# The convolution constants move ahead of x on the sync queue, half of x to ScalarE's queue, with nine first fillers

## The chip, the cores and the metric

The kernel runs on all 8 cores of one Trainium2 chip, one launch, with no traffic between the cores. Each core does 8 of the 64 rows of x. The metric is the device time of the slowest core in microseconds, the median of several executions.

## The reference

Each row of x holds two channels of 4096 samples. A convolutional front end turns it into 128 tokens of 64 features, and two transformer layers follow.

```python
h = jnp.stack([x[:, :D // 2], x[:, D // 2:]], axis=1)                                   # (64, 2, 4096)
h = _maxpool(jax.nn.relu(_bn(_conv1d(h, w1, b1, 1, 1), g1, be1, m1, v1)), 8)            # (64, 16, 512)
h = _maxpool(jax.nn.relu(_bn(_conv1d(h, w2, b2, 1, 1), g2, be2, m2, v2)), 4)            # (64, 64, 128)
h = _self_attn(h, wq, bq, wk, bk, wv, bv, gamma)
h = _bn(_conv1d(h, w3, b3, 2, 1), g3, be3, m3, v3)
...
h = h + attention with normalised keys and values (layer 0)
h = h + attention with rotary positions and a router over 8 SwiGLU experts, best two (layer 0)
h = h + causal attention with relu in place of softmax (layer 1)
h = h + a router over 8 GELU experts, best two (layer 1)
```

`_bn` is (x - m) * g / sqrt(v + 1e-5) + be. The change touches the loads ahead of the first line with `_conv1d` and nothing of what is computed.

## The kernel before

The program is written out by hand for each engine: SP, GpSimd (POOL), TensorE (PE), ScalarE (ACT) and VectorE (DVE), with semaphores between them. After the first convolution the eight rows of a core run as two streams of four, and tables of digits (`ORDER`) say in which order each engine takes steps of the two streams. Ahead of the streams stands a part that is common to both, and the change lies in it.

**Loads.** All weights come in seven packs. `conv` (128 rows x 303 floats, 151.5 KB) holds `w1t`, the first convolution's weights, and the scales and variances of both batch norms; the others are `conv2`, `tok`, `const`, `att`, `moe0` and `moe1`. The profile cuts digits from names, so `pack_conv` there stands for both `conv` (ScalarE's queue, 151.5 KB) and `conv2` (SP's queue, 384 KB). x is laid out beforehand as 48 rows (3 taps x 8 batch rows x 2 channels), cut along its length into four pieces of 1024 columns, 192 KB each. Piece n goes to partitions 0 to 47 (n = 0, 1) or 64 to 111 (n = 2, 3) of the buffer `xs`, which the profile calls `xw`; pieces 0 and 2 are the first columns of the two halves, 1 and 3 the last. `QUARTERS = (0, 2, 1, 3)` is the order of their loads. SP issues the four pieces and then the other six packs (lines 425 to 431 of the program), ScalarE issues `conv` as its first instruction (line 960). Each piece and each pack has a semaphore of its own.

**The fold.** When `conv` is in, ScalarE takes the square roots of the variances (L965, L967), VectorE the reciprocal (L1121), the product with the scale (L1123) and the scaled weights `w1s` (L1125). GpSimd makes the bias columns, waits for `conv2`, and writes the scaled weights of the second convolution (L480).

**The first convolution.** TensorE first runs `WARM_UP` = 12 matmuls of zeros (L616), which need no load: they serve only to keep the engine at work, and are called fillers here. Then it waits for `w1s` and computes eight matmuls of 512 columns (L624) that alternate between the halves: n = 0, 2, 4, 6 on the lower rows, n = 1, 3, 5, 7 on the upper ones. Every fourth column block has a wait on a piece of x:

```python
for n in range(NCH):                                  # NCH = 8
    half, at = n % 2, n // 2
    if at % 2 == 0:
        pe.wait_ge(x_in[2 * half + at // 2], 16)
```

So the first matmul waits for piece 0, the second for piece 2, the fifth for piece 1 and the sixth for piece 3. Each goes to a PSUM bank of its own, and VectorE reduces each bank by a max over 8 columns (L1132). Behind the eight matmuls TensorE runs `WARM_ON` = 10 more fillers (L629). The rectified result, half from ScalarE (L972) and half from VectorE (L1137), is the input of the second convolution (L669), which waits for all eight reductions and for L480's weights.

Of the kernel before, what the change touches and what calls it, by code (L numbers as in the profile page):

```python
# [26 lines left out]
B = B_ALL // CORES  # L27
# [4 lines left out]
HALF = D_IN // 2  # L32
TAPS = 3
# [20 lines left out]
NCH = HALF // 512  # L54
QUARTERS = (0, 2, 1, 3)

WARM_UP, WARM_ON = 12, 10
EPS = 1e-05
EPS_RMS = 1e-06
BIG = 3e38  # L60
# [43 lines left out]
def weave(order, *streams):  # L104

    for stream in streams:
        next(stream)  # L110
    for n in order:
        next(streams[int(n)], None)
    assert all(next(stream, "done") == "done" for stream in streams)
# [34 lines left out]
def build(nc, xtaps, srcs, out):  # L148
    ctx = ExitStack()
    with ctx:  # L150
# [3 lines left out]
        def sem(name):  # L154
            return ctx.enter_context(nc.semaphore(name))
# [22 lines left out]
        W, packs = {}, {}  # L178
        for name in PACKS:
            t = sb(f"pack_{name}", [128, width(name)])  # L180
            packs[name] = t
            at = 0
# [3 lines left out]
        landed = {name: sem(f"landed_{name}") for name in PACKS}  # L186
# [7 lines left out]
        xs = xw[:, 0:HALF // 2]  # L194
# [126 lines left out]
        x_in = [sem(f"x_in{n}") for n in range(4)]  # L321
# [100 lines left out]
        @block.sync  # L422
        def _(sp):
            def load(name):
                sp.dma_start(packs[name][:, :], srcs[name]).then_inc(landed[name], 16)

            for n in QUARTERS:
                r, at = 64 * (n // 2), HALF // 4 * (n % 2)
                sp.dma_start(xs[r:r + TAPS * 2 * B, at:at + HALF // 4], xtaps[n]).then_inc(x_in[n], 16)
            for name in ("conv2", "tok", "const", "att", "moe0", "moe1"):  # L430
                load(name)

            def store(u):
                for q in range(0, HB, 2):
                    yield

                    if q < POOLED:
                        sp.wait_ge(pooled[u], q + 2)
                    else:
                        sp.wait_ge(fin_ready[u], q + 2 - POOLED)  # L440
                    first = u * HB + q // 2
                    sp.dma_start(ov[:, first:first + PR + 1:PR, :], fin[u][:, q:q + 2, :]).then_inc(out_stored, 16)

            weave(ORDER["sync"], store(0), store(1))
            sp.wait_ge(out_stored, B // 2 * 16)
# [510 lines left out]

        @block.scalar
        def _(act):

            act.dma_start(packs["conv"][:, :], srcs["conv"]).then_inc(landed["conv"], 16)  # L960
            act.wait_ge(eps_ready, 1)

            A.activation(table_in[:, :], eps[:, :], ACT.Sqrt)
# [684 lines left out]
```

## Time and profile before

| | us |
|---|---|
| median of 3 runs (lowest, highest) | 159.6 (159.56, 160.56) |
| the profiled execution | 159.45 |
| its span on the slowest core, core 3 | 157.7 |
| spans of the eight cores | 155.9 to 157.7 |
| PE busy, DVE busy, ACT busy, POOL busy (core 3) | 144.4, 116.7, 62.9, 54.1 |

The span runs from a core's first to its last instruction. The times inside the profile count from the start of the span. PE's busy time includes the fillers.

### The profile page before, as it was taken

What the parts mean: (1) busy time and instruction counts of PE and PEld (TensorE: products, weight loads), DVE (VectorE), ACT (ScalarE), POOL (GpSimd) and SP (SyncE); (2) the same over time, 40 slices, a digit from 0 to 9 for tenths busy, and PEclk for the clock granted to TensorE, in tenths of its full rate; (3) what the DMA queues carried; (4) which work ended last, traced back from release to release, by engine and by line L of the source; (5) the groups of instructions that cost most, each with busy time, mean ns of one, the idle gap of its engine ahead of it and who ended that gap; (6) DMA issues with size and microseconds to landing.
All of it is one profiled execution on the core that took longest, in us unless ns stands there. A gap on an engine that the chain in (4) does not pass through costs nothing.

```text
span 157.7 us, 2530 instructions; the slowest of 8 cores (155.9 to 157.7 us)
## 1 busy us (share of the span) xinstructions
PE 144.4 (92%) x896; PEld 106.0 (67%) x896; DVE 116.7 (74%) x310; ACT 62.9 (40%) x141; POOL 54.1 (34%) x100
## 2 busy tenths in 40 slices
PE   6798999977699969999999999999999989999970
PEld 2233537643267726878668777899999967689970
DVE  0384467799977769854749887769889697878984
ACT  3110295632112655745175646550002222199800
POOL 4371437225188570002580000000400736503672
PEclk9999999999999999999999999999999999999997
DMA  4999940000000000000000000000000000000002
GB/s 112 184 375 325 329 165 4 0 0 2 0 4 0 2 2 0 0 0 4 0 0 0 0 2 4 0 0 4 0 0 0 4 0 0 2 0 4 0 0 67
DMA packets 2364, 6.29 MB, mean 40 GB/s; under 512 B 1264, under 2 KB 1392, under 8 KB 2096
## 3 DMA queue, kind: packets, MB, share of 16 engines
q1 hardware_dynamic: 2208, 5.98, 12.9%
q10 hardware_dynamic: 144, 0.16, 0.3%
q8 instruction: 7, 0.11, 0.3%
q14 instruction: 5, 0.04, 0.1%
HBM read 5.87 MB, written 0.26 MB: 39 GB/s over the span
## 4 chain that ended last, share of the span: by engine, by line
PE 69%; DVE 20%; DMA 3%; ACT 3%; issue 3%; DVEq 0%
PE PS L843 13%; PE PS L865 8%; PE PS L656 8%; PE PS L862 5%; PE PS L806 4%; PE PS L951 4%; DMA pack_conv<-conv 3%; PE PS L785 3%; DVE h1raw L1132 3%; PE PS L936 3%; PE PS L669 3%; PE PS L646 2%; PE PS L759 2%; PE PS L795 2%; DVE hidden L1246 2%
## 5 line engine op out<-in xcount | busy, mean ns | idle before, releaser
L656 PE MATMUL PS<-zeros 128*128 128x512 bf16 x106 | 28.5, 379 | 0.0
L843 PE MATMUL PS<-FT,w13h 128*128 128x512 f32 x44 | 17.9, 407 | 0.0
L843 PE MATMUL PS<-FT,w13l 128*128 128x512 f32 x44 | 17.2, 391 | 0.0
L1430 DVE TENSOR_TENSOR hidden<-PS,gates 128x512 f32<-128x512 f32 x22 | 14.5, 686 | 3.5 <-ACT gates L1073 3.2
L865 PEld LDWEIGHTS PS<-pack_moe,hidden 128*128 128x128 f32 x128 | 17.0, 191 | 0.0
L865 PE MATMUL PS<-pack_moe,hidden 128*128 128x64 f32 x128 | 16.9, 265 | 0.0
L587 POOL TENSOR_TENSOR rstd<-var,neg_half 128x2 f32<-128x2 f32 x4 | 2.8, 701 | 38.6 <-DVE var L1176 38.6
L1073 ACT ACTIVATE gates<-PS 128x512 f32<-128x512 f32 x22 | 12.3, 599 | 9.1 <-PE PS L843 7.9
L656 PEld LDWEIGHTS PS<-zeros 128*128 128x128 bf16 x106 | 10.2, 102 | 7.0 <-issue 1.2
L1230 DVE TENSOR_TENSOR combined<-PS,WT 128x512 f32<-128x512 f32 x16 | 11.0, 688 | 3.2 <-PE PS L865 2.4
L862 PE MATMUL PS<-pack_moe,hidden 128*128 128x192 f32 (+1 forms) x48 | 12.0, 331 | 0.0
L843 PEld LDWEIGHTS PS<-FT,w13h 128*128 128x128 f32 x44 | 8.3, 188 | 2.6 <-ACT gates L1073 0.6
L1237 DVE TENSOR_REDUCE H<-combined 128x64 f32<-128x576 f32 x8 | 9.2, 1147 | 0.2
L843 PEld LDWEIGHTS PS<-FT,w13l 128*128 128x128 f32 x44 | 8.3, 188 | 1.4
L1390 DVE TENSOR_REDUCE nmx<-PS 128x4 f32<-128x512 f32 x8 | 5.5, 689 | 5.0 <-PE PS L785 5.0
L527 POOL TENSOR_TENSOR combined<-combined 128x256 f32<-128x256 f32 (+2 forms) x12 | 5.9, 502 | 9.2 <-DVE combined L1230 8.8
L951 PEld LDWEIGHTS PS<-pack_moe,hidden 128*128 128x128 f32 x64 | 8.5, 192 | 0.3
L951 PE MATMUL PS<-pack_moe,hidden 128*128 128x128 f32 x64 | 8.4, 274 | 0.0
L785 PE MATMUL PS<-hidden,ublk 128*128 128x512 f32 x16 | 8.2, 591 | 0.0
L806 PEld LDWEIGHTS PS<-va,hidden 128*128 128x128 f32 x64 | 7.8, 192 | 0.5 <-issue 0.5
L1049 ACT ACTIVATE hidden<-hidden 128x512 f32<-128x512 f32 x8 | 5.0, 630 | 7.7 <-DVE hidden L1394 7.6
L806 PE MATMUL PS<-va,hidden 128*128 128x17 f32 x64 | 7.7, 254 | 0.0
(223 smaller groups left out, 313.1 us busy)
## 6 DMA issues: line engine op xcount, KB each, us to landing
pack_moe<-moe SPq DMA_DIRECT2D x1, 1952.0 KB, 17.8
pack_att<-att SPq DMA_DIRECT2D x1, 1034.5 KB, 12.2
xw<-xtaps SPq DMA_DIRECT2D x4, 192.0 KB, 5.7
pack_const<-const SPq DMA_DIRECT2D x1, 546.0 KB, 9.3
pack_moe<-moe SPq DMA_DIRECT2D x1, 512.0 KB, 18.5
pack_tok<-tok SPq DMA_DIRECT2D x1, 386.0 KB, 7.6
pack_conv<-conv SPq DMA_DIRECT2D x1, 384.0 KB, 6.8
out<-hidden SPq DMA_DIRECT2D x4, 64.0 KB, 1.7
```

What stands on the lines that cost most here:

```text
L527: c.mark(P.tensor_tensor(tmp[u][:, q, 0:n, :], tmp[u][:, q, 0:n, :], tmp[u][:, q, n:2 * n, :], ALU.add))
L656: T.matmul(bank(u, n), zeros[:, 0:128], zeros[:, :], start=True, stop=True)
L785: T.matmul(o, ublk[u][:, t // 2, t % 2, :], kblk[u][:, t // 2, :, :], start=False, stop=True)\
L806: ins = T.matmul(bank(u, 0)[:, at:at + VW], pT[s % 2][u][:, h, :], va[u][:, s, h // (NH // NKV), :], start=True, stop=True)
L843: ins = T.matmul(bank(u, k % 3), w[:, j, n, :].bitcast(F32R), FT[u][:, :, :].bitcast(F32R), start=(m == 0), stop=(m == 1))
L862: T.matmul(o[:, es[0] * C:(es[-1] + 1) * C], hh[u][:, NE + t, q * NT:(q + 1) * NT], w2r[:, t, 0:len(es) * C], start=True, stop=False)
L865: ins = T.matmul(o[:, e * C:(e + 1) * C], hh[u][:, e, q * NT:(q + 1) * NT], w2[:, e, :], start=False, stop=(e == es[-1]))
L951: ins = T.matmul(o[:, j * 128:(j + 1) * 128], gg[u][:, j, q * NT:(q + 1) * NT], gw2[:, j, :], start=False, stop=(j == NK - 1))
L1073: A.activation(sa[j % 3][u][:, :], bank(u, 2 * j % 3), ACT.Silu).then_inc(act_ready[u], 1)
L1230: V.tensor_tensor(tmp[u][:, q, 0:NE, :], o.rearrange("p (e c) -> p e c", e=NE), WT[k - 1][u][:, q, :].unsqueeze(2).broadcast_to([128, NE, ...
L1237: return V.tensor_reduce(out=dst[:, q, :], in_=tmp[u][:, q, :, :].rearrange("p e c -> p c e"), axis=AX, op=ALU.add)
L1430: V.tensor_tensor(hh[u][:, j, :], bank(u, (2 * j + 1) % 3), sa[j % 3][u][:, :], ALU.mult)\
```

## The change

The load of the `conv` pack goes from ScalarE's queue to the front of SP's. Pieces 0 and 2 of x follow it on SP; pieces 1 and 3 are issued by ScalarE, as its first two instructions. The six other packs follow on SP as before. The number of first fillers goes from 12 to 9. Waits and semaphores stay as they are.

```diff
-WARM_UP, WARM_ON = 12, 10
+WARM_UP, WARM_ON = 9, 10
...
             def load(name):
                 sp.dma_start(packs[name][:, :], srcs[name]).then_inc(landed[name], 16)
 
-            for n in QUARTERS:
+            load("conv")
+            for n in QUARTERS[:2]:
                 r, at = 64 * (n // 2), HALF // 4 * (n % 2)
                 sp.dma_start(xs[r:r + TAPS * 2 * B, at:at + HALF // 4], xtaps[n]).then_inc(x_in[n], 16)
             for name in ("conv2", "tok", "const", "att", "moe0", "moe1"):
                 load(name)
...
         @block.scalar
         def _(act):
-
-            act.dma_start(packs["conv"][:, :], srcs["conv"]).then_inc(landed["conv"], 16)
+            for n in QUARTERS[2:]:
+                r, at = 64 * (n // 2), HALF // 4 * (n % 2)
+                act.dma_start(xs[r:r + TAPS * 2 * B, at:at + HALF // 4], xtaps[n]).then_inc(x_in[n], 16)
             act.wait_ge(eps_ready, 1)
```

On SP, the whole list of loads before; `xw<-xtaps` are the pieces of x, `x4` that four stand in a row:

```order
L429 DMA xw<-xtaps 48x1024 x4
L425 DMA pack_conv2<-conv2 128x768
L425 DMA pack_tok<-tok 128x772
L425 DMA pack_const<-const 128x1092
L425 DMA pack_att<-att 128x2069
```

And after:

```order
L425 DMA pack_conv<-conv 128x303
L430 DMA xw<-xtaps 48x1024 x2
L425 DMA pack_conv2<-conv2 128x768
L425 DMA pack_tok<-tok 128x772
L425 DMA pack_const<-const 128x1092
L425 DMA pack_att<-att 128x2069
```

The constants stand first, two pieces of x are gone, and conv2 is the fourth load instead of the fifth.

On ScalarE, its first rows before:

```order
L960 DMA pack_conv<-conv 128x303
L963 ACT_TABLE_LOAD
L963 ACTIVATE table_in<-eps 128x1
L965 ACTIVATE sroot<-pack_conv,eps 128x80
L967 ACTIVATE scol0<-pack_conv,eps 128x3
```

And after:

```order
L962 DMA xw<-xtaps 48x1024 x2
L965 ACT_TABLE_LOAD
L965 ACTIVATE table_in<-eps 128x1
L967 ACTIVATE sroot<-pack_conv,eps 128x80
L969 ACTIVATE scol0<-pack_conv,eps 128x3
```

Two issues stand ahead of the table load where one stood, and the square root now waits for a load that SP issued. On TensorE the first row, L616, goes from x12 to x9 and nothing else moves.

## Rows read from the trace of the kernel before

**Rows 1.** The page's head and the spans of cores 0, 1 and 3.

```profile
span 157.7 us, 2530 instructions; the slowest of 8 cores (155.9 to 157.7 us)
...
core 0: 156.5 us, clock 0.998
core 1: 157.4 us, clock 0.997
...
core 3: 157.7 us, clock 0.994
```

**Rows 2.** Chain of waits of core 3 to 24 us: start us, us, what.

```profile
0.74 5.22 DMA pack_conv<-conv
...
6.87 0.30 DVE w1s L1125
...
7.22 1.18 PE PS L624 x4
8.40 2.63 DVE h1raw L1132 x5
...
11.38 1.89 DVE h1raw L1132 x3
...
13.90 2.87 PE PS L669 x12
```

**Rows 3.** Timeline to 14 us, the eight reductions, cores 0, 1, 3 in turn.

```profile
7.25 4.88 DVE L1132 TENSOR_REDUCE h1raw<-PS 128x64 f32<-128x512 f32 x8 [1.18 <-PE PS L624]
...
7.74 4.88 DVE L1132 TENSOR_REDUCE h1raw<-PS 128x64 f32<-128x512 f32 x8 [0.75 <-PE PS L624]
...
8.38 4.88 DVE L1132 TENSOR_REDUCE h1raw<-PS 128x64 f32<-128x512 f32 x8 [0.75 <-PE PS L624]
```

**Rows 4.** Timeline of core 3 to 14 us: first issues and ScalarE.

```profile
0.74 0.41 ACTq L960 DMA_DIRECT2D pack_conv<-conv  x1
...
0.74 1.77 SPq L429 DMA_DIRECT2D xw<-xtaps  x4
...
1.17 1.28 ACT L963 ACT_TABLE_LOAD   x1 [1.17 <-PEq L1638]
...
5.98 0.36 ACT L965 ACTIVATE sroot<-pack_conv,eps 128x80 f32<-128x80 f32 x1 [3.31 <-DMA pack_conv<-conv]
```

**Rows 5.** Loads of x: core 3's first two; then cores 3, 0, 1.

```profile
DMA to landing us min/median/max: 4.2/4.8/5.4
...
DMA to landing us min/median/max: 4.2/5.7/6.4
...
DMA to landing us min/median/max: 3.2/5.2/6.5
...
DMA to landing us min/median/max: 4.0/5.4/6.3
```

**Rows 6.** Stretches of core 3: engines' busy us, clock, DMA share, GB/s.

```profile
4.00:5.00 1.00, 1.00 (x3) 0.30 (x2) 0.00 (x0) 0.00 (x0) 0.00 (x0) 1.00 1.12 155
...
7.00:8.00 1.00, 0.78 (x4) 0.49 (x6) 0.63 (x2) 0.00 (x0) 0.84 (x4) 1.00 0.99 202
8.00:9.00 1.00, 1.00 (x6) 0.39 (x4) 0.62 (x2) 0.00 (x0) 0.67 (x3) 1.00 1.00 373
```

**Rows 7.** Timeline to 14 us, first fillers, cores 1, 3, 5 in turn.

```profile
1.19 5.29 PE L616 MATMUL PS<-zeros 128*128 128x512 bf16 x12 [1.19 <-DVE zeros L1111]
...
1.19 4.86 PE L616 MATMUL PS<-zeros 128*128 128x512 bf16 x12 [1.19 <-DVE zeros L1111]
...
1.19 4.11 PE L616 MATMUL PS<-zeros 128*128 128x512 bf16 x12 [1.19 <-DVE zeros L1111]
```

**Rows 8.** Timeline of core 0 to 14 us: fillers and first convolution.

```profile
1.19 4.96 PE L616 MATMUL PS<-zeros 128*128 128x512 bf16 x12 [1.19 <-DVE zeros L1111]
...
6.09 4.52 PE L624 MATMUL PS<-xw,w1s 48*128 48x512 f32 x16
```

**Rows 9.** Timeline of core 3 to 14 us, GpSimd's scaled weights for conv2.

```profile
9.47 1.80 POOL L480 TENSOR_TENSOR xw<-pack_conv,srowg 128x768 f32<-128x768 f32 x1 [0.72 <-DMA pack_conv<-conv]
```

## Prediction

> **What bounds the kernel now.** The profiled execution took 159.45 us, its slowest core spanned 157.7 us, so 1.75 us lie around the span; the median of the three timed runs is 159.6 us, 0.15 above, so a change of the span is added to 159.6 [rows 1]. The change touches the first ten microseconds only, so I read the chain of waits of the slowest core, core 3, from its start [rows 2]. The reader is to see three links: the landing of the convolution constants at 5.96 us (issued at 0.74, 5.22 us under way), the fold into w1s that ends at 7.17 us and releases the first convolution matmul at 7.22 us, and then VectorE: eight max reductions from 8.38 us. Row and reduction together say that a matmul's first result is 1.16 us behind the start of PE (7.22 to 8.38), and that eight reductions take 4.88 us without a gap, 0.61 us each [rows 2, 3]. They end at 13.26 us, and conv2 starts at 13.90 us.
>
> What follows is the same on every core: span minus the end of the eighth reduction is 144.4 us on core 0 (156.5 - 12.13), 144.8 on core 1 (157.4 - 12.62) and 144.4 on core 3 (157.7 - 13.26) [rows 1, 3]. So the question is when the eighth reduction ends on the slowest core.
>
> **The loads before.** The conv constants are alone on ScalarE's queue; SP issues the four loads of x at 0.74 us and then every 0.45 us, in the order in which the matmuls need them: numbers 0 and 2 (the two halves' first columns, for the first two matmuls), then 1 and 3 (for matmuls 5 and 6) [rows 4]. On core 3 the first two landed 4.2 and 5.4 us after their issues, at about 4.9 and 6.6 us; the last of four at about 2.1 + 6.4 = 8.5 us. On core 0 the last landed at 2.1 + 6.5 = 8.6, on core 1 at 2.1 + 6.3 = 8.4 us [rows 5]. The stretch is limited by the transfers: the DMA engines are fully busy from 4 to 9 us, but move 155 to 202 GB/s while the x loads run and 373 GB/s at 8 to 9 us, when the 128-row packs have begun [rows 6]. At some 190 GB/s a load of x (192 KB) costs about 1 us, and a byte that goes first delays every other one.
>
> **Part 1: the constants go first on SP.** They keep their issue at 0.74 us. Before, they stood beside loads 0 and 2; now they stand ahead of load 0 on one queue and beside load 1 on the other. No row shows this arrangement. The bound from one side is load 0, the first transfer of SP's queue before: 192 KB landed at about 4.9 us, so the smaller 151.5 KB land no later than that, 1.0 us earlier than now; from the other side nothing but the transfer beside them has changed, so they could land at 5.96 as now. I take 4.9 us: w1s is then ready at 4.9 + 1.2 = 6.1 us. As an isolated edit this would be worth 1.0 us of core 3's chain.
>
> **Part 2: loads 0 and 2 behind it, 1 and 3 on ScalarE's queue.** This is the term that decides. The first matmul needs load 0, the second load 2, and matmuls run in order. Load 0 is now issued at 1.18 and load 2 at 1.63 us, one slot (0.45 us) later than before, and the two loads that are needed last are issued at 0.74 and 1.15 us. Two queues that share the engines in turn would carry 0 beside 1 and then 2 beside 3: load 2 finishes with the last. The bytes ahead of the last are those of before (151.5 + 4 x 192 KB), so it lands when the last x load landed before: 8.4 to 8.6 us instead of 6.6 [rows 5]. If SP's queue were served first, load 2 would land behind the constants and load 0, and as those three were the first to land before as well, at 6.6 us, the lower bound; I take 8.5 us, because the sharing is what a transfer from the other queue did here (the constants, issued together with load 0, landed 1 us after it, between loads 0 and 2) [rows 2, 5].
>
> The Trainium skill says in DMA: Bandwidth & Descriptors, section "Issuing engines are not separate DMA queues", that DMAs issued by different engines run on the same 16 engines and interleave, and that issuing from several only saves the issue time. By that rule the second queue buys two issues (0.9 us of SP's time) and load 2 is no longer protected by its place; the trace agrees as far as it goes, since the queue of the constants was interleaved with SP's.
>
> The sum for the end of the eighth reduction: load 2 at 8.5, first result 1.16 behind it, seven reductions of 0.61 (4.27): 13.93 us. The first reduction (load 0 lands by 7 us) lies in the shadow of that wait. With the last landings of rows 5: core 0: 8.6 + 5.43 + 144.4 = 158.4; core 1: 8.4 + 5.43 + 144.8 = 158.6; core 3: 8.5 + 5.43 + 144.4 = 158.3 us. The slowest is at about 158.5 against 157.7: plus 0.8 us. Where now the faster cores have 1.2 us in hand, all of them end together. The break-even for core 3 is load 2 at 13.26 - 5.43 = 7.83 us.
>
> **Part 3: three fillers fewer.** Twelve 512-column fillers run from 1.19 us; one costs 0.43 us while TensorE is at its lower level, 1.2 GHz (512 columns in 0.43 us), and half that at 2.4 GHz (the granted clock is printed as 1.00 from 4 us on in these stretches although the spacing is that of the lower level, so I go by the spacing [rows 6, 7]). Nine end at about 5.1 us. On core 0 the twelve end at 6.15 us, just ahead of the first convolution matmul, and so would stand before earlier constants [rows 8]; without the cut, a matmul at 6.1 us would still just fit behind them (6.05 on core 3, 6.5 on core 1) [rows 7]. With load 2 at 8.5 us neither count delays anything: the cut is worth 0, at most 0.4 us on core 1 if the loads came early.
>
> **Other edits.** ScalarE issues two loads instead of one, so its table load starts 0.43 us later, at 1.6, and ends at 2.9 us; it then waits for the constants, as now (3.31 us of waiting) [rows 4]: 0. SP issues conv2 one slot (0.45 us) earlier; GpSimd takes it up at 9.47 us and needs 1.8 us, until 11.3, while conv2 starts at 13.9: covered by 2.6 us, and worth 0 even if the pack came 1 us later [rows 9]. tok, const and att follow by the same slot, behind the same bytes. Sum: 159.6 + 0.8 = 160.4 us; with core spans read to 0.1 us I forecast 160.3.
>
> **Rival A, slower: the clock does not rise in time.** The place is PE's gap between the ninth filler and the second matmul, 5.1 to 8.5 us, filled by one matmul alone. Before, core 5's fillers took 4.11 us in all, core 3's 4.86 and core 1's 5.29 [rows 7]. At 0.43 us apiece twelve take 5.1 and some latency, so on core 1 none ran at the upper level, on core 3 the last two ((5.29 - 4.86) / 0.215), on core 5 five. So most cores would have left the lower level after the ninth filler, during work that is now cut, with a gap behind it. If a core stays at 1.2 GHz, a convolution matmul (two passes) takes 0.86 us, more than a reduction of 0.61, and PE sets the pace: seven of them from 8.5 us. The clock rose after 3.0 us of continuous fillers on core 5 (seven slow ones) and not within 5.1 us on core 1; counted from 8.5 us that is 11.5 to 13.6. Taking 13.6, six matmuls are done, the seventh ends at about 14.1, the ten fillers of WARM_ON take 2.2, and conv2 starts at 16.3 instead of 13.9: 2.4 us, 162.0; at 11.5 us it is 15.2 and 160.9, and if it stayed low through the ten fillers as well, 8.5 + 7 x 0.86 + 4.3 = 18.8, 164.5. I price it 161.8. It decides as soon as one core of eight is caught, since the slowest counts. Against it: that one matmul and nine fillers may be work enough.
>
> **Rival B, faster: load 2 is early.** Loads to rows 0 to 47 and to rows 64 to 111 move at half the rate of 128-row packs [rows 6]; if they are limited by where they write, load 3 (the upper rows) beside load 0 (the lower rows) costs nothing, and load 2 lands near 7.3 us: eighth reduction at 12.7, minus 0.5. If SP's queue wins outright, load 2 lands at 6.6 to 7.0: 12.0 to 12.4, minus 0.9 to 1.2. So 158.4 to 159.1 us. The Trainium skill (SBUF — State Buffer, section "Can I just issue two DMAs to hit both halves?") says that two concurrent DMAs, at partition 0 and at partition 64, gained only 6% over one. That speaks against the first form; no run here has shown it.
>
> **Rival C, no effect:** load 2 near 7.8 us, the gain of the constants and the loss of the load in balance, 159.6 us.
>
> **Chances.** Forecast 0.45 (160.0 to 161.0, from load 2 at 8.2 to 8.9 and the spread of the cores), A 0.25 (160.9 to 164.5, most of it over 161.2), B 0.18, C 0.12. The range 158.6 to 162.3 leaves out a tenth at either end: the best form of B, and A's tail. About 1% (1.6 us) is what a measurement of this kernel can tell from no change. Faster by over 1% (below 158.0) needs more than B gives: 0.04. Slower by over 1% (above 161.2) is most of A and a little of the forecast: 0.25. The rest, 0.71, is within 1%.
>
> **What would show it.** In the profile after: the constants land by 4.9 us on the slowest core; PE's second matmul waits for a DMA of xw until 8.3 to 8.6; the first reduction is followed by an idle stretch of VectorE that a PE row ends; the eighth ends near 13.9. Rival A shows in convolution matmuls 0.86 us apart and a late conv2; B in no wait for xw and an end by 12.7. I am wrong in kind if load 2 lands before 7.8 us, or if the span moves without the eighth reduction.

## The result: 164.4 us, slower by 2.9%

| | before | after |
|---|---|---|
| median of 4 runs each (lowest, highest), us | 159.58 (159.28, 160.56) | 164.4 (164.06, 164.5) |
| ratio of after to before | | 1.0287, 95% interval 1.024 to 1.0334 |
| the profiled execution, us | 159.45 | 164.06 |
| slowest core, span in us | core 3, 157.7 | core 2, 162.3 |

The forecast of 160.3 us was wrong, and the time lies outside its range of 158.6 to 162.3. Rival A came, near the worst form that the prediction had priced: 164.5 us, with conv2 at 18.8 us.

Ratios and intervals, here and below, leave out executions more than 1.5% above the fastest of their kernel (below, two of six and two of twelve of a variant, in which single cores stood out, and one of the kernel before, 177.59 us, in which two cores of one die took over 175 us), while the medians take in every execution.

The spans of the eight cores come first; core 0, 2, 5 and 6 of the kernel after:

```profile
core 0: 160.0 us, clock 1.000
...
core 2: 162.3 us, clock 0.965
...
core 5: 162.2 us, clock 0.964
core 6: 159.4 us, clock 0.988
```

The two slow cores stand on different dies, and in the four executions the cores above 162 us are 2 and 5; 1, 3 and 4; 4 and 5; 0, 3, 4 and 6. So it is not one core or one die, and it changes from execution to execution. Before, core 3 had 157.7 us at a clock of 0.994 [rows 1].

Next the chain of waits of core 2 to 24 us (start us, us, what), which answers to [rows 2]:

```profile
1.19 5.65 DMA xw<-xtaps
...
6.97 8.13 PE PS L625 x16
15.10 3.59 PE PS L630 x10
18.70 2.83 PE PS L670 x12
```

Where VectorE's reductions were the link from 8.4 to 13.3 us, there is now TensorE alone: sixteen passes of the first convolution (two for each matmul) for 8.13 us, ten fillers, and conv2 at 18.6 instead of 13.90. The rest of the program is as long as before: 162.3 - 18.6 = 143.7 against 157.7 - 13.9 = 143.8 us. So all that was lost was lost ahead of conv2.

The timeline of the same core (start us, busy us; L617, L625, L630, L670, L967 and L1134 are before's L616, L624, L629, L669, L965 and L1132) answers to [rows 3, 4, 7]:

```profile
1.19 3.54 PE L617 MATMUL PS<-zeros 128*128 128x512 bf16 x9 [1.19 <-DVE zeros L1113]
...
5.12 0.36 ACT L967 ACTIVATE sroot<-pack_conv,eps 128x80 f32<-128x80 f32 x1 [1.97 <-DMA pack_conv<-conv]
...
7.91 0.70 PEld L625 LDWEIGHTS PS<-xw,w1s 48*128 48x128 f32 x4 [0.67 <-DMA xw<-xtaps]
...
8.52 0.69 DVE L1134 TENSOR_REDUCE h1raw<-PS 128x64 f32<-128x512 f32 x1 [1.75 <-PE PS L625]
...
10.02 1.29 DVE L1134 TENSOR_REDUCE h1raw<-PS 128x64 f32<-128x512 f32 x2 [0.81 <-PE PS L625]
...
11.73 1.29 DVE L1134 TENSOR_REDUCE h1raw<-PS 128x64 f32<-128x512 f32 x2 [0.42 <-PE PS L625]
...
15.14 0.69 DVE L1134 TENSOR_REDUCE h1raw<-PS 128x64 f32<-128x512 f32 x1 [0.42 <-PE PS L625]
...
18.62 1.56 PE L670 MATMUL PS<-h,xw 64*128 64x512 f32 x6
```

The eight reductions, one unbroken row before, now come in pairs with 0.42 us of waiting for PE between them: a pair starts 1.71 us behind the last (10.02, 11.73), so a convolution matmul takes 0.85 us. That is the lower level, 1.2 GHz. Piece 2 landed at 7.91 us, within 0.1 us of the break-even of 7.83 that the prediction gave for core 3, so the lateness of piece 2 by itself costs this core next to nothing: the prediction's own sum gives the end of the eighth reduction as 7.91 + 5.43 = 13.34 us. It ended at 15.14 + 0.69 = 15.83, and from there to conv2 it took 2.8 us where it had been 0.6, since the ten fillers behind the convolution run late and most of them at the lower level too (3.66 us instead of 2.33). The level costs the 4.7 us.

When the level fell is read from the stretches of core 2 (engines' busy us with counts for PE, PEld, DVE, ACT, POOL; granted clock; DMA share; GB/s):

```profile
4.00:5.00 1.00, 0.73 (x3) 0.10 (x1) 0.00 (x0) 0.00 (x0) 0.00 (x0) 1.00 1.09 246
5.00:6.00 1.00, 0.00 (x0) 0.00 (x0) 0.43 (x2) 0.55 (x2) 0.25 (x1) 1.00 1.03 174
6.00:7.00 1.00, 0.03 (x1) 0.06 (x1) 0.76 (x2) 0.00 (x0) 0.92 (x3) 1.00 1.01 240
7.00:8.00 1.00, 1.00 (x3) 0.33 (x4) 0.00 (x0) 0.00 (x0) 0.74 (x4) 0.76 0.95 271
8.00:9.00 1.00, 1.00 (x4) 0.69 (x5) 0.48 (x1) 0.00 (x0) 0.03 (x1) 0.50 1.13 357
...
14.00:16.00 2.00, 2.00 (x5) 0.42 (x4) 1.54 (x4) 0.00 (x0) 0.00 (x0) 0.50 0.99 320
16.00:18.00 2.00, 2.00 (x7) 0.72 (x6) 0.22 (x1) 0.00 (x0) 0.98 (x3) 0.56 1.04 363
18.00:20.00 2.00, 2.00 (x10) 0.79 (x9) 0.00 (x0) 0.00 (x0) 0.72 (x3) 1.00 0.93 336
```

Nine fillers took 3.54 us here, where a core that stays at the lower level takes 4.02; the 0.48 us are two fillers at half their time, so the core had reached 2.4 GHz by about 4.3 us. Then TensorE had nothing from 4.7 to 6.97 us, one matmul, and the wait for piece 2. A mean of 0.76 in the second from 7 us is full level to about 7.5 us and half behind it; 0.56 from 16 to 18 puts the return at about 17.8. From 7.91 us on TensorE is busy in every stretch, and it stayed at half its clock all the same.

The other cores show two milder forms, and core 5 is like core 2. Cores 4, 6 and 7 fell later and came back sooner, as in core 4's stretches:

```profile
9.00:10.00 1.00, 1.00 (x6) 0.47 (x4) 0.29 (x1) 0.00 (x0) 0.78 (x1) 0.62 1.02 361
10.00:12.00 2.00, 2.00 (x6) 0.69 (x4) 1.58 (x3) 0.00 (x0) 1.52 (x3) 0.50 1.01 357
12.00:14.00 2.00, 2.00 (x8) 0.68 (x5) 1.74 (x4) 0.51 (x1) 0.53 (x2) 0.84 0.96 306
```

Split in the same way, that is a fall at 9.2 and a return at 12.6 us; conv2 starts at 16.0, the span is 159.5. Cores 0, 1 and 3 had not risen when the convolution began. Their matmuls stand at the slow spacing until about 13 us, as core 0's rows show:

```profile
1.19 4.02 PE L617 MATMUL PS<-zeros 128*128 128x512 bf16 x9 [1.19 <-DVE zeros L1113]
...
6.63 7.52 PE L625 MATMUL PS<-xw,w1s 48*128 48x512 f32 x16 [1.41 <-DMA xw<-xtaps]
...
16.35 4.13 PE L670 MATMUL PS<-h,xw 64*128 64x512 f32 x18
```

Its mean clock is printed as 1.000, the best of all, for a core that is 3.5 us slower than before (160.0 against 156.5): the printed clock does not show the lower level at the start of an execution, and only the spacing of the matmuls does.

### The profile page after: what moved, and what is told of

It reads as the page before. It is cut to its first block, busy times and chain, and to the rows that moved or that the text cites. A ratio compares the mean times of both kernels' runs of the same rounds, so it can differ in the third digit from the quotient of the medians.

```text
span 162.3 us, 2524 instructions; the slowest of 8 cores (159.4 to 162.3 us)
## 1 busy us (share of the span) xinstructions
PE 148.6 (92%) x893; PEld 107.9 (67%) x893; DVE 116.4 (72%) x310; ACT 62.8 (39%) x141; POOL 53.8 (33%) x100
## 4 chain that ended last, share of the span: by engine, by line
PE 74%; DVE 16%; DMA 3%; ACT 3%; issue 2%; SPq 0%; DVEq 0%
PE PS L844 13%; PE PS L866 8%; PE PS L657 7%; PE PS L625 5%; PE PS L863 5%; PE PS L807 4%; PE PS L952 4%; DMA xw<-xtaps 3%; PE PS L786 3%; PE PS L937 2%; PE PS L670 2%; PE PS L647 2%; PE PS L630 2%; PE PS L760 2%; PE PS L796 2%
## 5 line engine op out<-in xcount | busy, mean ns | idle before, releaser
L625 PE MATMUL PS<-xw,w1s 48*128 48x512 f32 x16 | 8.1, 1039 | 2.2 <-DMA xw<-xtaps 2.2
## 6 DMA issues: line engine op xcount, KB each, us to landing
pack_moe<-moe SPq DMA_DIRECT2D x1, 512.0 KB, 18.8
```

The costliest lines, as they stand in the source:

```text
L625: T.matmul(PS[:, column(n), :], w1s[r, :], xs[r, at * 512:(at + 1) * 512], start=True, stop=True)\
```

## The experiments

The theories that they were to tell apart, numbered as in the first expectations: TensorE's clock is lost in the gap that the new loads leave between the fillers and the second matmul, where it has one matmul to do (Theory 1, "thin work" there); it is lost by the cut of the fillers alone (Theory 2); or the clock hardly matters and the late loads cost it all (Theory 3).

### Loads as in the change, twelve fillers

```diff
-WARM_UP, WARM_ON = 9, 10
+WARM_UP, WARM_ON = 12, 10
```

> The new order of loads with twelve first fillers (the cut of fillers undone). Theory 1, thin work: the clock is lost because between the fillers and the second convolution matmul (piece 2 of x, 7.9 to 8.4 us) TensorE has one matmul only; three more fillers shorten that gap from 3.2 to 2 us, so some cores keep 2.4 GHz and the slowest need not: 161 to 163.5 us. Theory 2, the cut alone did it: with twelve fillers the clock is as before and only the late piece 2 is left, 160.3 us. Theory 3, the clock hardly matters and the loads cost it all: 164.4 us as with nine.

Measured: four executions of 164.42, 159.94, 164.66 and 164.46 us, median 164.44; the kernel before had 159.35 (15 runs, 159.02 to 159.89). No interval is given, since the scatter of these executions is the effect itself. In the one at 159.94 every core spanned 157.4 to 158.1 us. In the others 3 or 4 of the eight cores stood at 159.5 or more, 10 of 32 in all, against 29 of 32 in the changed kernel. The profiled execution holds both kinds. Timeline of core 5, span 157.7:

```profile
1.19 4.24 PE L617 MATMUL PS<-zeros 128*128 128x512 bf16 x12 [1.19 <-DVE zeros L1113]
...
7.89 3.70 PE L625 MATMUL PS<-xw,w1s 48*128 48x512 f32 x14 [0.18 <-DMA xw<-xtaps]
...
9.05 4.28 DVE L1134 TENSOR_REDUCE h1raw<-PS 128x64 f32<-128x512 f32 x7 [0.61 <-PE PS L625]
...
13.98 4.56 PE L670 MATMUL PS<-h,xw 64*128 64x512 f32 x20
```

Two of its stretches (columns as above):

```profile
7.00:8.00 1.00, 0.82 (x4) 0.11 (x3) 0.25 (x1) 0.00 (x0) 0.56 (x3) 1.00 0.93 292
8.00:9.00 1.00, 1.00 (x6) 0.53 (x8) 0.44 (x1) 0.00 (x0) 0.02 (x1) 1.00 1.06 386
```

And of core 6, span 162.6:

```profile
1.19 4.35 PE L617 MATMUL PS<-zeros 128*128 128x512 bf16 x12 [1.19 <-DVE zeros L1113]
...
8.37 7.19 PE L625 MATMUL PS<-xw,w1s 48*128 48x512 f32 x14 [0.20 <-DMA xw<-xtaps]
...
19.02 1.56 PE L670 MATMUL PS<-h,xw 64*128 64x512 f32 x6
```

```profile
7.00:8.00 1.00, 1.00 (x2) 0.24 (x2) 0.00 (x0) 0.00 (x0) 0.74 (x4) 0.92 0.99 230
8.00:9.00 1.00, 0.80 (x3) 0.51 (x4) 0.69 (x1) 0.00 (x0) 0.00 (x0) 0.50 1.02 346
```

Same kernel, same execution, same die, fillers within 0.11 us of each other, second matmuls 0.5 us apart: fourteen passes take 3.70 or 7.19 us, and the granted clock is 1.00 on the one and 0.50 on the other from 8 to 9 us. So the order of loads alone can take the level away, with all twelve fillers in place, and it did in three executions of four, where it cost as much as the whole change (164.44 against 164.4 us). That is Theory 3's number, and above Theory 1's 161 to 163.5, but not for Theory 3's reason: the late piece without the loss of the level costs 159.94 - 159.35 = 0.6 us, read from the one execution that has it. Theory 2, the cut alone, is ruled out by the same three executions.

### Loads as before, nine fillers

```diff
-WARM_UP, WARM_ON = 12, 10
+WARM_UP, WARM_ON = 9, 10
```

> The kernel before with nine first fillers instead of twelve, loads as before. Theory 1 (the gap between fillers and second matmul counts, and here it is 1 to 2 us with steady work behind it): 159.6 to 161 us. Theory 2 (the cut alone did it): 163 to 164.4 us. Theory 3 (loads alone): 159.6 us, no difference.

Measured: 161.29 us (6 runs, 160.02 to 162.09) against 159.35, ratio 1.0099 (1.0059 to 1.0139). Timeline of its slowest core, core 7, span 160.3:

```profile
1.19 3.46 PE L616 MATMUL PS<-zeros 128*128 128x512 bf16 x9 [1.19 <-DVE zeros L1111]
...
7.32 7.10 PE L624 MATMUL PS<-xw,w1s 48*128 48x512 f32 x16 [2.67 <-DVE w1s L1125]
...
16.61 3.70 PE L669 MATMUL PS<-h,xw 64*128 64x512 f32 x16
```

The core had risen during the fillers (3.46 us for nine), stood idle for 2.67 us until w1s, and ran the convolution at half clock: 7.10 us for sixteen passes instead of 3.70. The cut has a price of its own, 1.9 us by the medians, where the prediction had written 0; the time lies just above Theory 1's 159.6 to 161 us and below Theory 2's 163. The prices of the two edits don't add: the loads with all fillers cost 5.1 us by the median (164.44 - 159.35), the cut alone 1.9, both together 4.8. The slowest core pays for the lower level once, whichever edit takes it away. What the cut adds to the new loads is how many cores are caught: 29 of 32 at 159.5 us or more instead of 10.

### Loads as in the change, twenty fillers

```diff
-WARM_UP, WARM_ON = 9, 10
+WARM_UP, WARM_ON = 20, 10
```

> The new order of loads with twenty first fillers, which keep TensorE at work until 7 to 8.5 us, when piece 2 lands. Theories 1 and 2: the clock is at 2.4 GHz from the second matmul on, only the late piece 2 remains: eighth reduction at 13.9 us and 160.3 us in all. Theory 3: 164.4 us.

Measured: 160.54 us (4 runs, 160.05 to 160.81), ratio 1.0075 (1.005 to 1.0101). No core of the traced execution lost the level, and in all four every span lies between 157.3 and 159.0 us. With the gap filled, 3.6 of the 4.8 us are gone, near the 160.3 us that Theories 1 and 2 gave. What is left splits by core. Core 2, where piece 2 sets the pace, span 158.2:

```profile
7.49 4.65 PE L625 MATMUL PS<-xw,w1s 48*128 48x512 f32 x16
...
8.65 0.69 DVE L1134 TENSOR_REDUCE h1raw<-PS 128x64 f32<-128x512 f32 x1 [1.51 <-PE PS L625]
...
9.60 4.28 DVE L1134 TENSOR_REDUCE h1raw<-PS 128x64 f32<-128x512 f32 x7 [0.26 <-PE PS L625]
```

And core 0, where twenty fillers end at 8.3 us and set it, span 159.0:

```profile
1.19 7.13 PE L617 MATMUL PS<-zeros 128*128 128x512 bf16 x20 [1.19 <-DVE zeros L1113]
...
8.25 3.80 PE L625 MATMUL PS<-xw,w1s 48*128 48x512 f32 x16
```

On the four cores that wait for piece 2 (1, 2, 3, 6) the spans are 157.9 to 158.2, so the late piece is worth 0.5 us against 157.7, the same as above; the rest of the 1.2 us is the long row of fillers.

### Twelve fillers, and four more between the first and the second matmul

```diff
-WARM_UP, WARM_ON = 9, 10
+WARM_UP, WARM_ON = 12, 10
...
+                if n == 0:
+                    for _ in range(4):
+                        T.matmul(PS[:, NCH - 1, :], zeros[:, 0:128], zeros[:, :], start=True, stop=True)
```

> The new loads with twelve first fillers and four more fillers between the first and the second convolution matmul, inside the wait for piece 2 (so they delay nothing while the clock is up: 4 x 0.215 = 0.86 us from about 7.5 us, and piece 2 lands at 7.9 to 8.7). Theory 1, thin work in that gap takes the clock away: it is kept now, 160 to 160.8 us in nearly every run, as with twenty first fillers. Rival, the state of the clock is settled by the fillers before 6.3 us alone: runs of 164.4 us in three of four, as with the same loads and twelve first fillers.

Measured: 160.49, 163.8, 160.85, 165.95, 162.13 and 162.02 us, median 162.07 against 159.47; ratio 1.0117 (1.0081 to 1.0153). At 159.5 us or more stood 5 of 48 cores, where the same loads without the bridge had 10 of 32. So work in the second half of the gap saves most cores, not all. That the first half, from the fillers' end to the first matmul, takes the level from the others is not shown: the traced execution, 160.49 us, is one in which every core kept it. There the cores span 158.3 to 158.7 us instead of 157.7 to 158.1, the price of four fillers in the way. Two executions of six came out near the 160 to 160.8 us that Theory 1 gave for nearly all, and two were about as slow as the rival's 164.4 (163.8 and 165.95): the direction as expected, the size not. As a cure it is worse than another order.

### Pieces 0 and 2 on ScalarE's queue, 1 and 3 behind the constants on SP, twelve fillers

```diff
-WARM_UP, WARM_ON = 9, 10
+WARM_UP, WARM_ON = 12, 10
...
-            for n in QUARTERS[:2]:
+            for n in QUARTERS[2:]:
...
-            for n in QUARTERS[2:]:
+            for n in QUARTERS[:2]:
```

> The two pairs of pieces change queues: SP issues the constants and pieces 1 and 3, ScalarE pieces 0 and 2, twelve fillers. What the second matmul waits for is then second on its queue beside late pieces: piece 0 at 5.0 us (where piece 1 landed in the new order), piece 2 at 6.9 to 7.8 us (where piece 3 landed). With the clock kept, eighth reduction at 7.4 + 5.43 = 12.8 us on the middle core and 13.2 on the slowest: 159.0 to 159.7 us. If the order on the queues did not decide when a piece lands, piece 2 would be at 8 us or later and the time 160.3 us or more.

Measured: 159.53 us (10 runs, 159.24 to 160.92), ratio 1.0024 (1.0002 to 1.0045). Piece 2 lands at 6.7 to 7.5 us on the eight cores, and one core in eighty seems to have lost the level (159.1 us at a clock of 0.987). The same two queues and bytes, almost without the loss: what matters is which piece stands where.

### Constants, pieces 2 and 3 on SP, pieces 0 and 1 on ScalarE's queue, twelve fillers

```diff
-WARM_UP, WARM_ON = 9, 10
+WARM_UP, WARM_ON = 12, 10
...
-            for n in QUARTERS[:2]:
+            for n in (2, 3):
...
-            for n in QUARTERS[2:]:
+            for n in (0, 1):
```

> SP issues the constants and pieces 2 and 3, ScalarE pieces 0 and 1, twelve fillers. Piece 2 is again behind the constants on SP, as piece 0 was in the new order, beside piece 1: it should land where piece 0 did there, 6.3 to 7.4 us, piece 0 at 5.0. Eighth reduction at 7.2 + 5.43 = 12.6 to 12.8: 159.0 to 159.5 us, a little under the swapped pairs (159.5).

Measured: 159.07 us (10 runs, 158.85 to 159.7), ratio 0.9993 (0.9981 to 1.0006): no difference. Lower halves on one queue, upper halves on the other, and the slowest of the four lands 5.7 to 6.3 us behind its issue on the eight cores, where the changed kernel has 6.2 to 6.7: 0.4 us earlier on the mean, from one traced execution each. Its constants, on core 6, are in no earlier than in the changed kernel, though what stands beside them is another piece:

```profile
5.30 0.36 ACT L968 ACTIVATE sroot<-pack_conv,eps 128x80 f32<-128x80 f32 x1 [2.15 <-DMA pack_conv<-conv]
```

### All five on SP in order of need, twelve fillers

```diff
-WARM_UP, WARM_ON = 9, 10
+WARM_UP, WARM_ON = 12, 10
...
             load("conv")
-            for n in QUARTERS[:2]:
+            for n in QUARTERS:
...
-            for n in QUARTERS[2:]:
-                r, at = 64 * (n // 2), HALF // 4 * (n % 2)
-                act.dma_start(xs[r:r + TAPS * 2 * B, at:at + HALF // 4], xtaps[n]).then_inc(x_in[n], 16)
```

> The constants first on SP and all four pieces of x behind them on SP in the old order, nothing on ScalarE's queue, twelve fillers. If the second queue made the constants and piece 2 late (the constants' semaphore landed 0.3 us behind the piece that shared the engines with them), then here the constants land by 4.5 us, piece 0 by 5.3, piece 2 by 6.6; TensorE starts when its fillers end, 6.3 us, the eighth reduction ends at 6.3 + 1.16 + 4.88 = 12.3 and the time is 158.3 to 158.8 us. If the constants alone are no faster than beside a piece (5 to 5.5 us) and x waits behind them, piece 2 lands at 7 us and the time is 159.4 us or more.

Measured: 158.95 us (12 runs, 158.4 to 159.37) against 159.32 (29 runs), ratio 0.9973 (0.9958 to 0.9989). Timeline of its slowest core, core 6, span 156.6:

```profile
1.19 5.22 PE L617 MATMUL PS<-zeros 128*128 128x512 bf16 x12 [1.19 <-DVE zeros L1111]
...
3.93 0.36 ACT L965 ACTIVATE sroot<-pack_conv,eps 128x80 f32<-128x80 f32 x1 [1.70 <-DMA pack_conv<-conv]
...
6.34 3.70 PE L625 MATMUL PS<-xw,w1s 48*128 48x512 f32 x16
...
7.50 4.87 DVE L1132 TENSOR_REDUCE h1raw<-PS 128x64 f32<-128x512 f32 x8 [1.93 <-PE PS L625]
```

With nothing beside them the constants are in at 3.9 us (3.0 to 3.9 on the eight cores). On this core PE waits for no load at all, and the twelve fillers are what ends last; on six of the others single weight loads still wait up to 0.75 us for a piece of x. The time lies just above the 158.3 to 158.8 us that was expected, and the gain, 0.4 us by the medians, is far under 2%.

### The same with nine fillers, and with eleven

```diff
-WARM_UP, WARM_ON = 12, 10
+WARM_UP, WARM_ON = 9, 10
```

> As the kernel with everything on SP's queue, with nine fillers. Theory 1 (thin work ahead of the convolution loses the clock): the fillers end at 5.1 us, the first matmul waits for piece 0 and the folded constants until 5.5 to 6 us and steady work follows, a gap of under 1 us, so less is lost than with nine fillers and the old loads (161.29 us): 158.5 to 160.5 us. If nine fillers are too few whatever the gap, 161 to 162 us.

Measured: 159.92 us (12 runs, 158.24 to 163.11), ratio 1.0018 (0.9991 to 1.0045) without the two at 163.11 and 162.96, whose core 0 took 161.3 and 161.2 us. Timeline of core 0, span 157.5, where most of its cores have 155.8 to 156.2:

```profile
1.19 4.02 PE L617 MATMUL PS<-zeros 128*128 128x512 bf16 x9 [1.19 <-DVE zeros L1111]
...
5.14 6.54 PE L625 MATMUL PS<-xw,w1s 48*128 48x512 f32 x16
```

No gap at all, and sixteen passes still take 6.54 us instead of 3.70: this core had not risen yet. At 157.5 us or more stood 19 of 96 cores, and 1 of 96 with twelve fillers, so nine are too few even without a hole behind them.

```diff
-WARM_UP, WARM_ON = 12, 10
+WARM_UP, WARM_ON = 11, 10
```

> Constants and all pieces on SP's queue, eleven fillers instead of twelve. The fillers' end sets the start of the convolution there, and the last of twelve costs 0.215 to 0.43 us: 158.6 to 158.8 us where no core loses the clock; a gap of at most 0.4 us should lose none. If eleven are already too few for some phases, single runs of 160 us appear and the mean is no better than with twelve (158.95).

Measured: 158.81 us (6 runs, 158.68 to 159.06) against 159.47, ratio 0.996 (0.9947 to 0.9973). It is faster than both kernels by an interval that leaves out 1, if by less than 1% of the kernel before. Whether eleven fillers beat twelve is not shown: the intervals of the two ratios overlap (0.9947 to 0.9973 and 0.9958 to 0.9989).

## Why the prediction was wrong

**What bounds the kernel: right.** The part behind conv2 is as long as before to 0.1 us, and everything was decided ahead of it.

**Part 1, the constants: nearly, on core 3 only.** Taken at 4.9 us, "no later than" the 4.9 us of load 0 before, they were in at 5.00 to 5.44 us on the eight cores, so that bound did not hold. Core 3, with 5.96, had been the latest: before, the eight cores had them at 4.2 to 6.0 us, and the mean is 5.2 us before and after. First on SP's queue is thus no better than alone on ScalarE's, as long as the other queue carries a load as well. With all five loads on SP they take 3.0 to 3.9 us, so what a neighbour on the other queue costs is 1.1 to 2.4 us, which the prediction did not separate. That mattered for a better version, not for this result.

**Part 2, piece 2 is late: the landing right, a little too dear.** It landed at 7.9 to 8.4 us on the eight cores instead of 8.5, last of the four pieces, and its lateness is worth 0.5 to 0.6 us where 0.8 was written. The rule of the Trainium skill quoted there, that DMAs of several engines run on the same 16 engines and interleave, agrees with this: a place behind two transfers on one queue did not keep piece 2 ahead of the other queue's pieces.

**The sum behind it: this step failed.** The sum reads "load 2 at 8.5, first result 1.16 behind it, seven reductions of 0.61": behind the wait VectorE sets the pace, which holds only while TensorE is at 2.4 GHz. The wait was priced as lateness alone, and not for what it does to the clock of an engine that has one matmul in it. On core 2 TensorE set the pace with 0.85 us for each matmul, the eighth reduction ended at 15.8 us and conv2 started at 18.6, instead of 13.93 and about 14.6. The loads do this without the cut: with all twelve fillers three executions of four took 164.4 to 164.7 us, and with twenty, which fill the gap, the time was 160.54, close to the forecast. (That the slowest core was taken at 158.5 us, where the sum for core 1 gives 158.6, is of no weight.)

**Part 3, three fillers fewer: failed by the same omission.** The cut was "worth 0". It looked only at whether the fillers stand in the way, and not at what they do. Nine fillers with before's loads cost 1.9 us. With the new loads they are the difference between 10 and 29 cores in 32, and between three executions in four and all of them, but not in the median (164.44 and 164.4 us). The row that said so was in hand: core 1 needed 5.29 us for twelve, so after nine it had not risen [rows 7], and rival A spelled this out. The sum then took it as a side case with a chance of 0.25, though the prediction had itself written that one core of eight is enough.

**Rival A: right in its mechanism, with two things it did not see.** That its dearest case, 164.5 us, lies 0.1 us from the measured time is in part luck, as it belongs to another course of events. It was priced for cores that have not risen. Those are cores 0, 1 and 3, with conv2 at 16.35 to 17.05 us where 15.2 to 16.3 was worked out. The slowest cores, 2 and 5, are ones that had risen within the fillers and fell again at 7.2 to 7.5 us, in a gap that held one matmul. And the lower level lasted through the whole convolution and the ten fillers behind it, for which the prediction had kept its worst case alone (18.8 us; measured 18.62). Against it stood "that one matmul and nine fillers may be work enough", which was no evidence.

The Trainium skill describes in TensorE: Matmul & The Clock Gate, section "HAM oscillation — how this bites in real kernels", a kernel whose bursts of matmuls are parted by waits for DMAs and begin each time on the low clock. The trace agrees in kind: core 2's clock was 1.00 to about 7.5 us and 0.50 from the wait for piece 2 on.

**Rival B: refuted.** It wanted load 2 at 7.3 us or earlier, and it landed at 7.9 to 8.4 us. The last of the four pieces had landed at 7.6 to 8.6 us on the eight cores before (8.4 to 8.6 on the three of [rows 5]), so the upper rows beside the lower ones saved nothing that shows; the pairs on two queues had 0.4 us. **Rival C** was a balance of gain and loss; core 2's piece 2 stood near its break-even, and the clock made it void.

**The other edits: 0, as said.** GpSimd's scaled weights for conv2 end at 8.97 + 1.81 = 10.8 us on core 2, long before 18.6.

**Open.** Why a core that falls at 7.5 us comes back at 17.8, and one that falls at 9.2 at 12.6, though TensorE is busy without a break in both; and which property of a core or a launch decides whether it falls. A fall was not provoked at a chosen moment. That the gap and not some other effect of the new loads takes the level rests on three variants: twenty fillers and the bridge, which put work into it, and the swapped pairs, which shorten it.

## What to carry to other kernels

Fillers that wait for nothing can still be holding the clock: before cutting some, read in the timeline of every core, by the spacing of matmuls, when each core rises, and what gap follows. A metric that takes the slowest of eight cores turns a loss that strikes one core in three into one that three executions in four have. Price a wait of TensorE twice, for its lateness and for the clock behind it. Here the loads did best on one queue in the order of need, by 0.3% over the kernel before; a second queue that carries only what nobody waits for in that stretch was not tried.

## What the runs showed of the hardware

- A load's completion is held up by a neighbour on another queue. 151.5 KB of constants issued at 0.74 us are in after 2.3 to 3.2 us when the other queue is empty (all five loads on SP), and after 4.3 to 4.7 in the changed kernel, where ScalarE's queue carries two pieces of x, although they are the first bytes of their own queue. Before, first on ScalarE's queue with the pieces on SP's, it was 3.5 to 5.2 us. The Trainium skill says in DMA: Bandwidth & Descriptors, section "Queues, rings and completion order", that the semaphore increment is a strongly ordered write which lands only after every earlier write of that DMA engine, across its queues. The runs agree with this, and do not prove it against a plain sharing of the engines.
- TensorE can lose its upper level after having risen: fillers at 2.4 GHz until 4.7 us, clock 0.50 from 7.5 to 17.8 us, though it was busy in every stretch from 7.91 us on (core 2 of the changed kernel).
- Two cores of one execution of one kernel, with loads 0.5 us apart, ran the same fourteen passes in 3.70 and in 7.19 us.
